# Products of zeros on TensorE between the steps of a cross attention

**Trace summary.** The page is one execution under the profiler, slowest core; times in us unless marked ns, Lnnn a source line. Parts: engine busy times, 40 slices in busy tenths (PEclk is TensorE's granted clock), DMA queues, the critical chain, the costliest instruction groups (busy, mean ns, idle before and its releaser), DMA issues.

```text
span 285.6 us, 11579 instructions; the slowest of 8 cores (281.2 to 285.6 us)
## 1 busy us (share of the span) xinstructions
PE 250.7 (88%) x4993; PEld 154.2 (54%) x4993; DVE 202.4 (71%) x440; ACT 187.3 (66%) x380; POOL 145.2 (51%) x127
## 2 busy tenths in 40 slices
PE   6658897997899899987998899998999899989794
PEld 2525442355766475653663656656366564645673
DVE  1498626989656967958949688687776869659723
ACT  1555533884648768667587676876568687785285
POOL 4240242999907831865907828097280835646100
PEclk9785569999759999999999999999599999999999
DMA  5999000000700023060041601306013100220000
GB/s 135 346 249 301 19 0 3 1 2 6 223 2 2 2 76 81 5 223 3 2 125 30 225 3 44 106 10 223 2 32 100 30 3 6 76 76 2 5 5 14
DMA packets 14097, 19.97 MB, mean 70 GB/s; under 512 B 1696, under 2 KB 10464, under 8 KB 13920
## 3 DMA queue, kind: packets, MB, share of 16 engines
q1 hardware_dynamic: 13760, 19.07, 21.7%
q10 hardware_dynamic: 288, 0.17, 0.2%
HBM read 19.14 MB, written 0.10 MB: 67 GB/s over the span
## 4 chain that ended last, share of the span: by engine, by line
PE 63%; DVE 16%; ACT 8%; issue 6%; POOL 3%; DMA 2%; ACTq 0%; DVEq 0%; POOLq 0%
PE ps L798 15%; PE ps L816 7%; PE ps L872 6%; PE ps L890 6%; PE ps L926 6%; PE ps L746 5%; PE ps L844 4%; DVE xmax L1227 3%; PE ps L948 3%; PE ps L721 2%; DMA in_a<-pack_a 2%; DVE ffn_in L1414 2%; DVE by_sin L1343 2%; ACT raw L1065 1%; PE ps L941 1%
## 5 line engine op out<-in xcount | busy, mean ns | idle before, releaser
L609 POOL TENSOR_TENSOR by_cos<-raw,rot_cos 128x512 f32<-128x512 f32 x41 | 52.1, 1281 | 52.1 <-ACT raw L1065 51.9
L798 PE MATMUL ps<-w_qkv,xs 128*32 128x512 f32 (+1 forms) x656 | 65.8, 511 | 4.6 <-issue 1.3
L618 POOL TENSOR_TENSOR by_sin<-by_sin,by_cos 128x512 f32<-128x512 f32 x41 | 51.7, 1279 | 0.6
L1065 ACT COPY raw<-ps 128x512 f32<-128x512 f32 x41 | 23.9, 583 | 17.1 <-PE ps L798 16.6
L798 PEld LDWEIGHTS ps<-w_qkv,xs 128*32 128x32 f32 x656 | 17.4, 111 | 32.3 <-issue 15.1
L624 POOL TENSOR_TENSOR raw<-raw,rinv_high 128x384 f32<-128x384 f32 (+2 forms) x13 | 10.8, 833 | 45.1 <-DVE ps L1377 45.1
L1343 DVE TENSOR_TENSOR by_sin<-ps,rot_sin 128x512 f32<-128x512 f32 x41 | 27.8, 682 | 7.4 <-ACT raw L1065 6.8
L1104 ACT COPY qkT<-ps 128x512 f32<-128x512 f32 x41 | 23.5, 583 | 11.7 <-PE ps L816 11.4
L1352 DVE SCALAR_TENSOR_TENSOR by_sin<-ps,by_sin 128x512 f32<-128x512 f32 x41 | 27.1, 686 | 5.0 <-POOL by_sin L618 2.4
L816 PE MATMUL ps<-in_a,by_sin 128*128 128x128 f32 x164 | 24.8, 283 | 2.5 <-ACT qkT L1104 1.4
L1331 DVE TENSOR_REDUCE ps<-squares 128x8 f32<-128x512 f32 x41 | 26.5, 680 | 0.2 <-ACT squares L1085 0.2
(11 more groups left out here) (131 smaller groups left out, 422.3 us busy)
## 6 DMA issues: line engine op xcount, KB each, us to landing
w_qkv<-Wqkv SPq DMA_DIRECT2D x18, 512.0 KB, 6.7
w_o<-Wo SPq DMA_DIRECT2D x6, 512.0 KB, 4.0
in_c<-pack_c SPq DMA_DIRECT2D x1, 2048.0 KB, 14.0
w<-W SPq DMA_DIRECT2D x6, 341.0 KB, 3.2
w<-W SPq DMA_DIRECT2D x6, 192.0 KB, 3.3
in_w<-pack_w SPq DMA_DIRECT2D x1, 384.0 KB, 7.4
in_a<-pack_a SPq DMA_DIRECT2D x1, 320.0 KB, 5.8
in_w<-pack_w SPq DMA_DIRECT2D x1, 256.0 KB, 6.9
```

The source lines that it names most:

```text
L609: nc.gpsimd.tensor_tensor(by_cos[:, slot].rearrange("p (k h d) -> p k h d", k=2, d=HDIM), raw[:, slot].rearrange("p (k h d) -> p k h d", k ...
L618: nc.gpsimd.tensor_tensor(by_sin[:, slot], by_sin[:, slot], by_cos[:, slot], ALU.add).then_inc(rot_done.sem, 1)
L798: mm = nc.tensor.matmul(ps[WIN * q:WIN * q + WIN, FILL[n % 2], width * i:width * i + width], xs[:, WIN * slot:WIN * slot + WIN], weights[: ...
L1065: nc.scalar.copy(raw[:, FILLED[at][part], :], ps[:, bank, :]).then_inc(raw_copied.sem, 1)
```

**Timings so far.**

| what | value |
|---|---|
| time, median of 3 runs | 287.71 us (286.65 to 288.87) |
| time of the profiled execution | 287.71 us |
| its span, slowest core | 285.6 us |
| spans of the 8 cores | 281.2 to 285.6 us |
| mean granted TensorE clock, 8 cores | 0.928 to 0.945 |
| TensorE matmul busy | 250.7 us (88%) |
| VectorE busy | 202.4 us (71%) |
| ScalarE busy | 187.3 us (66%) |
| GpSimd busy | 145.2 us (51%) |

**Task.**

```python
x = x + tanh(g_xattn[0]) * xattn(layernorm(x), ctx, ctx, mask)   # 4 x 256 x 128, 16 heads, softmax over 256 keys
...
def ffn(x):
    for i in range(6):
        x = attn_layer(shift_tokens(x), Wqkv[i], q_scale[i], k_scale[i], Wo[i]) + x   # windows of 32, 16 heads of 64
        x = ffn_layer(shift_tokens(x), ln_g[i], ln_b[i], W1[i], b1[i], W2[i], b2[i]) + x
    return x
x = x + tanh(g_ffn[0]) * ffn(layernorm(x))
```

**Modification.** Four more products of zeros are issued ahead of the first turn. Between the steps of the cross attention further ones are issued, as many as `CROSS_ZEROS` says, 33 in all, each [128x128] by [128x512] in bf16, into a bank that the step after it overwrites (for the first two places, a bank of the keys). They stand ahead of a wait. In `turn_maxima` the wait for the negated maxima moves behind the other waits. The rounds `t` have theirs between the wait for the bank and the wait for the maxima. The helper `stay_warm` is moved up and otherwise as it was. The local layers are unchanged.

```diff
--- before.py
+++ after.py
@@ -42,9 +42,11 @@
 NCH = len(CHUNKS)
 CARRY = 2 * WIN
 STORED = SEQ - CARRY
-WARM_UPS, WARM_WIDTH = 10, 512
+WARM_UPS, WARM_WIDTH = 14, 512
 
 ZEROS_FIRST = 3
+CROSS_ZEROS = {"turn_x": 3, "queries": 1, ("s", 2): 3, ("max", 0): 6, ("t", 0): 2, ("max", 1): 2, ("t", 2): 3, ("max",
+               2): 3, ("t", 4): 2, ("t", 5): 1, ("max", 3): 3, ("t", 6): 2, ("t", 7): 2}
 
 A_X, A_C, A_ID, A_END = 0, TILES * DIM, 2 * TILES * DIM, 2 * TILES * DIM + P
 B_WQ, B_WK = 0, GROUPS * P
@@ -629,6 +631,14 @@
         @block.tensor
         def _(pe):
 
+            def stay_warm(n, bank=FILL[0]):
+                for _ in range(n):
+                    nc.tensor.matmul(ps[:, bank, :], still[:, 0:P], still[:], start=True, stop=True, skip_group_check=True)
+
+            def cross_zeros(at, bank):
+
+                stay_warm(CROSS_ZEROS.get(at, 0), bank)
+
             pe.wait_ge(zeros_set, 1)
             for _ in range(WARM_UPS):
                 nc.tensor.matmul(ps[:, 0, 0:WARM_WIDTH], still[:, 0:P], still[:, 0:WARM_WIDTH], start=True, stop=True)
@@ -638,10 +648,12 @@
             for t in range(TILES):
                 mm = nc.tensor.transpose(ps[:, 1, tile_cols(t)], in_a[:, A_C + DIM * t:A_C + DIM * t + DIM], ident)
             mm.then_inc(cT_mm, 1)
+            cross_zeros("turn_x", K_BANKS[-1])
             pe.wait_ge(xn_done, TILES)
             for t in range(TILES):
                 mm = nc.tensor.transpose(ps[:, 0, tile_cols(t)], x_normed[:, t, :], ident)
             mm.then_inc(xnT_mm, 1)
+            cross_zeros("queries", K_BANKS[-1])
             pe.wait_ge(w_q_loaded, 16)
             pe.wait_ge(xnT_out, 1)
             for m in range(GROUPS):
@@ -672,6 +684,7 @@
                 m, j = divmod(i, 2)
                 if i == 0:
                     pe.wait_ge(xq_out, GROUPS)
+                cross_zeros(("s", i), xbank("s", i))
                 pe.wait_ge(xk_out, 2 if i == 1 else m + 1)
                 bank_free_for("s", i)
                 for t in range(TILES):
@@ -686,6 +699,7 @@
 
                 m, j = divmod(i, 2)
                 bank_free_for("t", i)
+                cross_zeros(("t", i), xbank("t", i))
                 pe.wait_ge(xmax_in, m + 1)
                 for k in range(TILES):
                     for e in range(2):
@@ -697,13 +711,14 @@
 
             def turn_maxima(m):
 
-                pe.wait_ge(xneg_done, m + 1)
                 if m == 0:
                     pe.wait_ge(xk_out, 3)
                 if m == 1:
                     pe.wait_ge(xv_out, 1)
                 if m >= 2:
                     pe.wait_ge(xmax_in, m - 1)
+                cross_zeros(("max", m), TAIL[m % 2])
+                pe.wait_ge(xneg_done, m + 1)
                 for t in range(TILES):
                     turn = nc.tensor.transpose(ps[:, TAIL[m % 2], tile_cols(t)], neg_max[:, m, t, :], ident)
                 turn.then_inc(xmaxT_mm, 1)
@@ -740,10 +755,6 @@
                 pe.wait_ge(xattT_out, t + 1)
                 nc.tensor.matmul(ps[:, TAIL[t], P:2 * P], x_attT[:, t, :], in_w[:, B_WXO:B_WXO + DIM], start=True, stop=True)\
                     .then_inc(xy_mm, 1)
-
-            def stay_warm(n, bank=FILL[0]):
-                for _ in range(n):
-                    nc.tensor.matmul(ps[:, bank, :], still[:, 0:P], still[:], start=True, stop=True, skip_group_check=True)
 
             def zeros(name, at, part, bank):
```

**Outcome.** Run time went up by 7.9%.

The changed kernel takes 310.2 us (median of 12 executions, 307.84 to 318.74) against 287.32 us before (284.97 to 288.87); the ratio is 1.079, with a 95% interval of 1.0745 to 1.0829. It is 22.9 us slower, where 6.5 us faster was forecast.

The account below looks back on a forecast made before the run. VectorE's maxima were taken to bound the cross attention up to about 30 us, then TensorE at half clock from 31.3 us. 0.6 + 6.1 + 0.5 = 7.2 us gain; 287.7 - 7.2 + 0.7 = 281.2 us, range 278.8 to 285.0.

Parts of the forecast that it names:

- The local layers move forward unchanged: Local layers, after the cross attention: they start earlier and otherwise cost nothing more; no term in the sum.
- The clock still falls in the cross attention: Strongest rival: each zero takes about 0.43 us, 14 us in all, time about 292 us; slower by over 1% had 0.05.
- The clock falls in the local layers instead: Milder rival: the fall at 20 us moves to the local layers and takes half the gain, 284.5 us; no chance given.
- a slower end: Whole kernel: slower by over 1%, chance 0.05; the strongest way there was the clock still falling, about 292 us.
- The gain in the cross attention: Cross attention: 0.6 us from the keys, 6.1 to the end of the last values, 0.5 from output turns, 7.2 us.
- zeros that outlast their wait: Cross attention: 33 zeros of about 0.27 us, 8.9 us in all, nearly all in waits; 0.7 us allowed as cost.
- The start of the score maxima: Cross attention, after the projections: queries end 1.7 us earlier, but ScalarE and GpSimd limit the keys' gain to some 0.6 us.
- the last negated maxima: Cross attention, VectorE: about 0.9 us less lost to TensorE waits, so about 30.4 instead of 31.34 on the old start.
- the stretch from there to the end of the last values: Cross attention's end: turn 0.35, addition 0.42, scores 0.40, two exponents 1.02 each, half of 1.73 for values; ends at 34.5.
- the turn of the maxima: Cross attention, TensorE: counted as 0.35 us directly after the last negated maxima at about 30.4 us.
- the two last exponents: Cross attention's end: 1.02 us each, counted after a round of scores and before the last values.
- The turns of the output: Output turns after the last values: run at full speed, bringing 0.5 us more.

**Why the prediction was wrong.**

The prediction was 281.2 us (278.8 to 285.0); the change takes 310.2. The step that failed is the sentence "The local layers move forward unchanged", which put their cost at nothing. Their work is unchanged and starts 3.8 us earlier on the mean core, but it then takes 258.6 us (301.6 - 43.0) instead of 236.4 (283.2 - 46.8), 22.2 us more.

**The main cause** is the place of the instructions. In the changed kernel's trace TensorE's idle times without a wait stand 256 instructions apart, and each of the long ones ends 1.3 to 1.5 us after an instruction packet of 16,384 bytes has landed: the program comes in blocks of 256. 64 additional instructions ahead of the local layers moved every block's end to another place in them, several into the dense runs of local scores and values. There TensorE reaches the end before the next block is there. Put into the kernel before, with nothing else, 32 one-column products, which are 64 instructions, took it from 289.07 to 313.55 us, with the cross attention as slow as ever. Taking 32 such products out of the changed kernel gave 284.8 to 285.3 us, and adding 96, so that all moved on by a whole block, gave 286.23 us in one execution (both beside 289.07).

**Where the 22.2 us lie.** TensorE's idle time without a wait rose from 4.6 to 15.7 us per core, 11.1 us. Its time at clock 0.50 in the local layers rose from 12.7 to 35.3 us, 22.6 us. At most half of that can be lost, an estimate of 11.3 us if TensorE bounded all of it. Together that is 22.4, enough to hold all of the loss. With the stream back in its old place both went back (idle 5.4 us and half clock 14.2 us with the 32 products left out, 5.3 and 14.4 us with 96 added), and with the 64 instructions alone both rose (17.9 and 34.2 us), so the low clock comes with the pauses and not with the cross attention's full clock. That each fall is caused by one pause is argued from their order in time; pauses of 2.30 and 1.79 us had no fall behind them.

**The rivals.** "The clock still falls in the cross attention", at 292 us, did not happen: half-clock time ahead of the local layers went from 20 to 28 us per core to 0 to 3.4. "The clock falls in the local layers instead", at 284.5 us, named a symptom that came, but as a trade for the full clock ahead of them, which the runs refute. No rival named the instruction stream, and a slower end had a chance of 0.05. The profile before held the hint: "issue" pauses of up to 0.7 us on its slowest core and 1.8 us on another, many of them in the one-column products of zeros ahead of the down steps, 31, 12, 14 and so on, which take block ends away from work and set the place of what follows.

**The gain in the cross attention** was forecast as 7.2 us, with 0.7 off for zeros that outlast their wait; 3.8 us came. By the slowest cores:
- The start of the score maxima moved forward by 1.0 us (16.46 to 15.45), better than the 0.6 forecast, and the last negated maxima came at 29.81 us, where 29.8 (30.4 less 0.6) was forecast.
- The term that was mis-sized most is the stretch from there to the end of the last values: 4.1 us were forecast (30.4 to 34.5) and 7.2 came (29.81 to 36.98). The forecast let the turn of the maxima start at once. TensorE works in the order of the program, and first it had 16 products of the values, four products of zeros and a round of scores to do: the turn began at 31.44 us, 1.6 us late. The kernel before had the same queue (31.34 to 32.55 us). The forecast also let the two last exponents follow each other; between them ScalarE stood idle for 0.94 us, while TensorE did values, two zeros and the scores of the last round. After the last exponent the values took 1.1 us more, not half of 1.73.
- Zeros on the chain cost more than 0.7 us. The chain of waits after holds five groups of them between 23 and 35 us: 0.60, 0.54, 0.32, 0.75 and 0.54 us, 2.75 in all. The three before the last turned maxima (0.75) are part of the 1.6 us above.
- The turns of the output, forecast to gain 0.5 us, took 1.31 us after and 1.34 before: in the kernel before the clock had risen again at 40.3 us, as they began.

The rows of the changed kernel for the second point, and the old turn below them:

```profile
29.64 0.17 DVE L1248 SCALAR_TENSOR_TENSOR v_row<-xmax,v_row 128x8 f32<-128x8 f32 x1
30.78 0.82 PE L636 MATMUL ps<-still 128*128 128x512 bf16 x3
31.44 0.38 PE L723 MATMUL ps<-in_a,v_row 128*128 128x128 f32 x2
...
32.88 1.03 ACT L1041 ACTIVATE by_sin<-ps 128x1024 f32<-128x1024 f32 x1 [0.70 <-PE ps L708]
...
34.85 1.02 ACT L1041 ACTIVATE by_sin<-ps 128x1024 f32<-128x1024 f32 x1 [0.57 <-PE ps L708]
```

```profile
32.55 0.69 PE L708 MATMUL ps<-in_a,v_row 128*128 128x128 f32 x2
```

**What was right:** the clock stays up, the query projection takes half its time (1.97 for 3.56 us), and with the stream in its old place the change is a gain, 1.4% in the kernel that leaves the 32 products out and 1.0%, by one execution, in the one that adds 96 and leaves nothing out. That is still less than the 2.3% forecast.

**What to carry to other kernels.**

Added instructions have a price that no stage shows: they move all that follows against the blocks in which the engine's program arrives, and on a long, dense TensorE stream that price (24.5 us for 64 instructions here) can be far above what is being tuned. When a change far upstream slows untouched stages, look in the waits for "issue" inside the densest runs, count the places, and test with a pad of one-column products up to a whole block or back to the old place. Judge a change to an engine's stream at equal place, or the comparison measures the place.

**What the runs showed of the hardware.**

- One instruction packet of 16,384 bytes took 0.9 to 1.8 us on the slowest core after, and in its eight longest pauses TensorE went on 1.3 to 1.5 us after it had landed.
- On the slowest core after, the packet of the next block mostly started up to 2.4 us after the first instruction of the running block, but in seven cases 4 to 6 us after (at 207.73 us for a block that began at 201.80). In six of the seven other transfers were under way: the DMA share from the block's first instruction to the packet's start was 0.36 to 0.88, as in the first row below. Place 8378 had 0.02 and started late all the same; the second row is a block whose packet started after 2.1 us. Over the five kernels' complete cores, 182 of 289 blocks with other packets busy for over 20% of that time started over 3 us late, and 59 of the 857 others. That the transfers cause the delay was not tested.

```profile
201.80:207.73 5.93, 5.09 (x125) 3.71 (x126) 3.27 (x7) 3.63 (x7) 5.36 (x4) 1.00 0.86 247
94.72:96.82 2.10, 2.10 (x86) 0.99 (x79) 1.93 (x4) 1.45 (x3) 1.36 (x2) 1.00 0.04 8
```

- How long a pause gets varies from core to core: at place 6842, four of the six complete cores of the changed kernel stood still for 1.2 to 1.8 us, one for 3.19 and one not at all. That fits the spread of its spans, 294.0 to 308.7 us, where the kernel before had 281.2 to 285.6.
- On the slowest core of the changed kernel the clock fell at 42.2 us for 6.8 us, over the first projections of the local layers, after the sparse end of the cross attention, so part of its gain was given back there.
